# A two-layer decoder on eight cores: another order of the same steps on four engines

## The chip, the cores and the metric

The kernel runs on all 8 cores of one Trainium2 chip. A core computes 2 of the 16 sequences by itself; no core waits for another. The time is that of the slowest core, in microseconds (us) on the device, the median of 3 runs.

## The reference

Six stages follow each other, and behind each one the sum of its input and its result is layer-normalised: `x = layernorm(x + stage(x))`. With 128 tokens a sequence and a width of 256 they are:

0. causal self-attention, 16 heads of 16;
1. cross-attention to a context of 128 rows, 32 heads of 8, with a rotary turn by two positions per token;
2. a feed-forward of 1024 with a router: a softmax over 8 experts, the best two, and a low-rank term of each expert (rank 8) in both layers;
3. causal latent attention, 16 heads, whose keys and values come from a vector of 64, with rotary parts;
4. a second cross-attention like stage 1;
5. a gated feed-forward with weights rounded to -1, 0, 1 and activations rounded to 8 bits.

Every attention is `softmax(q k^T * scale) v` for each head, followed by an output product.

## The kernel before, in words

A **unit** is one stage for one of the core's two sequences: unit 2p is stage p for sequence 0, unit 2p+1 for sequence 1, so 12 units in all. The attention stages work on groups of 4 heads (4 groups in stages 0 and 3, 8 in stages 1 and 4), numbered in the names of steps. For group g the chain is: `S` on TensorE (scores of 4 heads into one of two PSUM banks, `S` L558; in the cross stages one product on 64 of the 128 rows, the lower half for even g and the upper for odd g, L583 to L586), `R` on VectorE (row maxima, L1086), `M` on VectorE (scores minus maxima, L1091), `X` on ScalarE (exponential, L866), `PT` on TensorE (4 transposes, L589), `PT` on ScalarE (two copies out of PSUM, L874), `PV` on TensorE (product with the values, L599), `PV` on ScalarE (a copy, L883), `PO` on TensorE (transpose back, L623) and `PO` on VectorE (division by the sums, L1120; named `PV` in the latent stage). Every buffer of this chain is double, so `S` of group g waits for `M` of g-2, `M` for `X` of g-2, `PV` for the division of g-2. A unit ends with `oT`, `y`, and on VectorE `y`, `stats`, `var`; GpSimd takes `var` to the power -1/2 (L1401), and VectorE's `xn` (L1158) writes the unit's output, on which `xT` of the unit two further on waits.

The other steps that matter here: `kx`, `kT`, `v`, `q`, `qT` make keys, values and queries of a cross unit, and GpSimd's `kT` (L1378) spreads the keys over 4 products of 1 us; `prep0` to `prep5` (L667) multiply weights of the latent stage ahead of time; `ru0` to `ru4` (VectorE, L1163) are the router's 19 tiny dependent instructions and four copies; `H`, `D`, `A`, `Y` are the routed feed-forward; `Q0` to `Q3` (L538, L1075, L1417) make 4 heads of latent queries each, on TensorE, ScalarE, VectorE and GpSimd in turn; `ternary0` to `ternary8` (L1108) round the weights of the last stage, 2048 columns a step, on VectorE; `wabs` and `wsum` find their mean. `warm0` and `warm1` (L467) are 6 and 5 products of ones whose result nobody reads.

The order of the work is written out by hand: the dictionary `ORDER` (L85) holds, for each of TensorE (PE), ScalarE (ACT), VectorE (DVE) and GpSimd (POOL), one text per unit. `order_of` (L160) reads a step's unit from its `>` signs, each of which moves it one unit on, and `walk` (L171) emits the steps in that order:

```python
for u, line in enumerate(ORDER[engine]):
    for name in line.split():
        ph, s = units[u + name.count(">")]
        order.append((ph, s, name.lstrip(">")))
```

So `>>kx` in the text of unit 0 is `kx` of unit 2. A step carries its own waits on semaphores, each engine runs its steps strictly in the order written, and where a step waits, everything behind it on that engine waits too. The DMA queue (SyncE, L396) has an order of its own; three of its transfers wait for computed steps: `lora_w1` for `prep1` (L431), the last stage's raw weights for `prep5` (L433), its biases for `y` of unit 7 (L437).

Of the kernel before, what the change touches and what calls it, by code (L numbers as in the profile page):

```python
# [50 lines left out]
class Phase:  # L51
# [15 lines left out]
    def at(self, name, s, k=None):  # L67
# [19 lines left out]
        "xT warm0 warm1 qk qkT v S0 >xT S1 >qk S2 >qkT PT0 S3 PV0 PT1 >v PO0 PT2 >S0 PV1 PV2 PT3 PO1 >S1 PV3 "  # L87
        "PO2 >S2 >PT0 PO3 >>kx >PV0 oT0 >PT1 y",
        ">kT S3 >v PT2 >xT PV1 PO0 >q PO1 PT3 PV2 PV3 >qT PO2 PO3 >S0 >S1 oT0 >>kx y",
        "PT0 S2 S3 PV0 PT1 prep0 PT2 PO0 >kT S4 S5 PV1 >v PV2 PT3 >xT PO1 S6 PO2 >q PT4 PV3 S7 PV4 >qT PT5 "  # L90
        "PO3 prep1 PT6 PO4 PV5 >S0 >S1 PV6 PT7 PO5 prep2 PV7 PO6 >PT0 PO7 >S2 >S3 >PV0 oT0 >PT1 y",
        "PO0 S4 S5 prep3 PV1 >xT PO1 PT2 PT3 >ru0 PV2 S6 S7 PT4 PO2 PT5 PV3 prep4 PO3 PV4 prep5 PO4 PV5 PT6 "
        "PT7 PO5 >zT PV6 PV7 PO6 PO7 >spread oT0 >H0 y",
        "H1 D0 >xT D1 >ru0 A Y >zT y",
        "spread H0 >xT wsum >down H1 >cT D0 >Q0 D1 >Q1 >S0 >Q2 >S1 >Q3 A Y y",
        "PT0 S2 PT1 >xT >down S3 PV0 PT2 PV1 >cT >Q0 PV2 >Q1 PT3 >S0 >Q2 PV3 >Q3 >S1 oT0 >S2 oT1 >>kx >PT0 y",
        "PT1 >kT S3 >v PV0 >xT PV1 >q PT2 PT3 PV2 >qT PV3 >S0 >S1 oT0 oT1 >>kx >PT0 >S2 >S3 y",
        "PT1 >kT PV0 PT2 S4 S5 PO0 PV1 >v >xT PO1 PV2 >q PT3 S6 S7 PO2 PT4 PV3 >qT PT5 PV4 >S0 >S1 PO3 PO4 "
        "PT6 PV5 PT7 PO5 PV6 PV7 >PT0 PO6 PO7 >S2 >S3 oT0 >PT1 >PV0 y",
        "PO0 PT2 S4 S5 PV1 PV2 PT3 PO1 S6 PO2 PT4 S7 PV3 PV4 PT5 PO3 PV5 PT6 PO4 PO5 PT7 PV6 >xqT PV7 PO6 PO7 "  # L100
        ">GV0 oT0 >GV1 >GV2 y",
# [4 lines left out]
        "xT qkT >xT sines X0 >qkT PT0 X1 X2 PV0 PT1 PT2 X3 PV1 PT3 >X0 PV2 PV3 >PT0 >X1 oT0",  # L106
        "PT1 >kT PV0 X2 >v >xT X3 PV1 PT2 PT3 PV2 PV3 >qT oT0",
        "X0 X1 PT0 X2 PT1 PV0 PT2 >kT PV1 X3 >v X4 PT3 >xT PV2 X5 PV3 PT4 prep0 X6 PV4 PT5 >qT prep1 PT6 PV5 "
        "X7 PT7 PV6 >X0 PV7 prep2 >PT0 >X1 oT0",
        "PV0 X2 PT1 PV1 X3 PT2 >xT X4 >ru0 PT3 prep3 X5 PV2 PT4 PV3 prep4 PT5 X6 PV4 prep5 X7 PT6 PV5 PT7 PV6 "  # L110
        "PV7 >zT oT0",
        "spread H0 H1 >xT D0 D1",
        "ru0 wabs0 wabs1 wabs2 zT spread >xT >down H0 >cT D0 H1 >Q0 D1",
        "Q1 Q2 Q3 X0 X1 PT0 >xT X2 >down PT1 >cT PT2 >Q0 X3 >Q1 PT3 >Q2 >Q3 oT0 >X0 oT1",
        "PT0 X1 PT1 >kT X2 >v >xT X3 PT2 PT3 >qT oT0 >X0 oT1",
        "X1 PT0 X2 PT1 >kT X3 PV0 PT2 >v PV1 >xT X4 PV2 PT3 X5 PT4 PV3 >qT PT5 PV4 X6 X7 PT6 PV5 PT7 >X0 PV6 "
        "PV7 >X1 >PT0 oT0",
        "PV0 PT1 X2 X3 PT2 PV1 PT3 X4 PV2 X5 PT4 PV3 X6 PV4 PT5 PV5 X7 PT6 PT7 PV6 >xqT PV7 oT0",
# [4 lines left out]
        "qk angles v xT R0 R1 M0 M1 >qk R2 M2 R3 M3 PO0 >R0 >v >M0 PO1 PO2 >>xT >R1 sines >M1 PO3 >>kx >R2 "  # L123
        ">M2 y stats var >R3 xn",
        "M3 PO0 >q PO1 PO2 PO3 >R0 >M0 >R1 >M1 y >>kx >R2 stats >M2 var >R3 >M3 xn",
        "PO0 R4 M4 PO1 R5 R6 PO2 M5 >q R7 M6 M7 PO3 PO4 >R0 >M0 PO5 >R1 >M1 PO6 PO7 >R2 >R3 >M2 >M3 y stats "
        "var >>xT >PO0 xn",
        "R4 M4 R5 M5 PO1 >ru0 >ru1 R6 >ru2 M6 PO2 >ru3 R7 PO3 M7 >ru4 PO4 PO5 PO6 PO7 >W0 y stats var xn",
        "zT W1 D0 >ru0 D1 A >ru1 >ru2 >ru3 >ru4 y stats var xn",
# [1472 lines left out]
```

## Time and profile before

| | us |
|---|---|
| three runs | 242.72, 242.74, 243.66 (median 242.74) |
| the profiled execution | 242.89 |
| its span, slowest core (core 5) | 240.8 |
| spans of the eight cores | 238.0 to 240.8 |
| busy on core 5: PE, DVE, ACT, POOL | 207.4, 169.3, 118.8, 64.0 |

The profile is of one execution. "Busy" is time with an instruction at work; a matmul's end is modelled, and matmuls overlap by 0.07 to 0.16 us. "PEclk" is the clock granted to TensorE, 1.00 for 2.4 GHz. A number in square brackets behind an instruction is the idle time of its engine before it, with what ended it.

### The profile page before, as it was taken

How to read it: one execution, taken by the hardware profiler on the slowest of the kernel's cores; microseconds unless marked ns; L12 is line 12 of the kernel's file. 1: busy time of each engine (PE TensorE's matmuls, PEld its weight loads, DVE VectorE, ACT ScalarE, POOL GpSimd, SP SyncE). 2: the span in 40 equal slices, each digit the busy share in tenths (PEclk: the TensorE clock that was granted, in tenths of full speed). 3: DMA queues.
4: the chain of work that ended last, by engine and by line, in shares of the span. 5: the costliest groups of instructions: out<-in, count | busy, mean ns of one | idle time of the engine just before them, and what ended most of it. 6: DMA issues, size and time to landing. Idle time of an engine off the chain costs nothing.

```text
span 240.8 us, 4322 instructions; the slowest of 8 cores (238.0 to 240.8 us)
## 1 busy us (share of the span) xinstructions
PE 207.4 (86%) x1448; PEld 140.4 (58%) x1448; DVE 169.3 (70%) x450; ACT 118.8 (49%) x289; POOL 64.0 (27%) x91
## 2 busy tenths in 40 slices
PE   3779999899999889889996988999989999882662
PEld 4423545475655449669984877889856545451140
DVE  0364577596579863584579467999789878968983
ACT  2033655355765584783525134244444676663440
POOL 3030503720801000231247322422451340304201
PEclk9985999999999999999999999999999999998557
DMA  5889999500050029300000000000001300000001
GB/s 93 213 224 327 347 234 318 163 3 0 3 174 0 4 90 275 162 0 3 0 0 5 0 0 3 0 0 0 3 0 61 140 0 3 0 3 0 1 0 44
DMA packets 9365, 17.43 MB, mean 72 GB/s; under 512 B 4256, under 2 KB 6560, under 8 KB 8320
## 3 DMA queue, kind: packets, MB, share of 16 engines
q1 hardware_dynamic: 9344, 17.16, 23.8%
q8 instruction: 12, 0.20, 0.3%
q14 instruction: 9, 0.07, 0.1%
HBM read 16.89 MB, written 0.26 MB: 71 GB/s over the span
## 4 chain that ended last, share of the span: by engine, by line
PE 63%; DVE 19%; issue 8%; ACT 6%; POOL 2%; DMA 1%; POOLq 0%; DVEq 0%; SPq 0%; ACTq 0%
PE bank L585 10%; PE bank L594 7%; PE bank L618 4%; DVE row_max L1088 4%; PE bank L663 4%; PE bank L723 3%; PE bank L613 3%; PE bank L554 3%; PE bank L550 2%; PE bank L493 2%; PE bank L580 2%; PE bank L625 2%; PE bank L758 2%; PE bank L641 2%; PE bank L725 1%
## 5 line engine op out<-in xcount | busy, mean ns | idle before, releaser
L1088 DVE TENSOR_REDUCE row_max<-bank 128x4 f32<-128x512 f32 x48 | 32.6, 686 | 11.8 <-PE bank L585 10.8
L880 ACT COPY probsT<-bank 128x256 f32<-128x256 f32 x96 | 31.1, 379 | 16.5 <-PE bank L594 16.2
L871 ACT ACTIVATE probs<-shifted 128x512 f32<-128x512 f32 x48 | 30.5, 639 | 15.3 <-DVE shifted L1096 15.0
L1096 DVE TENSOR_TENSOR shifted<-bank,row_max 128x512 f32<-128x512 f32 x48 | 32.6, 686 | 2.5
L585 PE MATMUL bank<-kdiag,qkT 64*128 64x512 f32 x80 | 32.2, 658 | 0.7 <-POOL kdiag L1389 0.4
L594 PE MATMUL bank<-ident,probs 128*128 128x128 f32 x192 | 29.9, 278 | 2.2 <-ACT probsT L880 1.6
L594 PEld LDWEIGHTS bank<-ident,probs 128*128 128x128 f32 x192 | 21.4, 141 | 9.5 <-ACT probs L871 4.5
L1404 POOL TENSOR_TENSOR rs<-var,minus_half 128x1 f32<-128x1 f32 x12 | 6.6, 548 | 66.7 <-DVE var L1156 66.7
L1131 DVE RECIPROCAL rec<-bank 128x4 f32<-128x4 f32 x48 | 8.5, 177 | 13.8 <-PE bank L625 9.9
L1389 POOL TENSOR_TENSOR kdiag<-qkT,cross_mask 128x512 f32<-128x512 f32 x16 | 16.1, 1038 | 0.0
L1421 POOL TENSOR_TENSOR kdiag<-kdiag 128x512 f32<-128x512 f32 x8 | 10.6, 1323 | 18.0 <-DVE kdiag L1083 9.8
L888 ACT COPY ov_sb<-bank 128x128 f32<-128x128 f32 x40 | 10.7, 269 | 8.5 <-PE bank L618 8.4
L618 PE MATMUL bank<-probsT,v_cross 128*32 128x128 f32 x256 | 13.6, 284 | 0.8 <-DVE o_sb L1133 0.6
L585 PEld LDWEIGHTS bank<-kdiag,qkT 64*128 64x128 f32 x80 | 8.9, 187 | 8.1 <-issue 6.4
L1133 DVE TENSOR_TENSOR o_sb<-bank,rec 128x32 f32<-128x32 f32 (+2 forms) x48 | 11.3, 236 | 1.7
L625 PE MATMUL bank<-ident,ov_sb 128*128 128x128 f32 x40 | 11.2, 296 | 1.0 <-ACT ov_sb L888 0.9
L618 PEld LDWEIGHTS bank<-probsT,v_cross 128*32 128x32 f32 x256 | 5.6, 108 | 10.6 <-issue 5.0
L863 ACT COPY kdiag<-bank 64x512 f32<-64x512 f32 x8 | 4.6, 579 | 12.2 <-PE bank L550 12.2
L820 ACT COPY xT<-bank 128x256 f32<-128x256 f32 x10 | 3.8, 377 | 13.4 <-PE bank L463 13.4
L625 PEld LDWEIGHTS bank<-ident,ov_sb 128*128 128x128 f32 x40 | 5.5, 140 | 7.7 <-ACT ov_sb L888 5.1
L893 ACT COPY oT<-bank 128x256 f32<-128x256 f32 (+1 forms) x10 | 4.6, 457 | 10.7 <-PE bank L641 10.7
L723 PE MATMUL bank<-xT,w_lora_w 128*128 128x128 f32 x64 | 9.8, 275 | 0.0
(206 smaller groups left out, 424.1 us busy)
## 6 DMA issues: line engine op xcount, KB each, us to landing
raw<-in_lat_o SPq DMA_DIRECT2D x1, 2048.0 KB, 18.0
w_lora_w<-in_lora_w SPq DMA_DIRECT2D x1, 1280.0 KB, 20.9
raw<-in_lat_kv SPq DMA_DIRECT2D x1, 1024.0 KB, 9.1
w_lora_w<-in_lat_q SPq DMA_DIRECT2D x1, 1024.0 KB, 12.3
w_lora_w<-in_lora_w SPq DMA_DIRECT2D x1, 1024.0 KB, 5.8
raw<-in_bit_gate SPq DMA_DIRECT2D x1, 1024.0 KB, 7.0
raw<-in_bit_val SPq DMA_DIRECT2D x1, 1024.0 KB, 11.9
raw<-in_bit_out SPq DMA_DIRECT2D x1, 1024.0 KB, 13.8
```

The source lines that it names most:

```text
L585: mm = pe.matmul(sbank[:, :], qkT[rows, s, g * 2 // ph.groups, :], keys.rearrange("p h t -> p (h t)"), start=not ph.causal, stop=True)
L594: mm = pe.transpose(pT_bank[j // 2][:, j % 2 * T:(j % 2 + 1) * T], probs[:, g % 2, j, :], ident[:, :])
L618: mm = pe.matmul(pv_bank[g % 2][OVW * j:OVW * (j + 1), 0:T], v[:, s, h * step:h * step + OVW], probsT[:, g % 2, j, :], start=True, stop=True)
L625: pe.transpose(pv_bank[g % 2][:, T:2 * T], ov_sb[:, g % 2, :], ident[:, :]).then_inc(sem["po_ps"], 1)
L723: pe.matmul(bank[q][:, f * T:(f + 1) * T], w["lora_w1"][:, c, cols], xT[:, s, c, :], start=(f == 0 and c == 0), stop=False, skip_group_che ...
L871: nc.scalar.activation(probs[:, g % 2, :, :], shifted[:, g % 2, :, :], ACT.Exp, scale=float(ph.scale)).then_inc(sem["p_exp"], 1)
L880: nc.scalar.copy(probsT[:, g % 2, 2 * j:2 * j + 2, :].rearrange("p h t -> p (h t)"), pT_bank[j][:, 0:2 * T]).then_inc(sem["pT_sb"], 1)
L888: nc.scalar.copy(ov_sb[:, g % 2, :], pv_bank[g % 2][:, 0:T]).then_inc(sem["ov_sb"], 1)
L1088: V.tensor_reduce(row_max[:, g % 2, :], s_bank[g % 2][:, :].rearrange("p (h t) -> p h t", h=HG), AX_X, ALU.max).then_inc(sem["row_max"], 1)
L1096: V.tensor_tensor(shifted[:, g % 2, :, :], s_bank[g % 2][:, :].rearrange("p (h t) -> p h t", h=HG), bc(row_max[:, g % 2, :], 2, T), ALU.su ...
L1133: V.tensor_tensor(o_sb[:, s, HG * g * dv:HG * (g + 1) * dv].rearrange("p (h d) -> p h d", h=HG), pv[:, :, 0:dv], bc(rec[:, g % 2, :], 2, d ...
L1389: P.tensor_tensor(kdiag[:, s, HG * g:HG * (g + 1), :], bc(qkT[:, s, 2 + chunk, :], 1, HG), bc(mask, 2, T), ALU.mult).then_inc(sem["k_diag" ...
```

## The change

Only the texts of `ORDER` differ. Each engine's steps are the same (295 on PE, 220 on ACT, 281 on DVE, 56 on POOL); no step, wait or buffer is added or removed. The diff, whole:

```diff
@@ -84,74 +84,74 @@
 
 ORDER = {
 "PE": [
-    "xT warm0 warm1 qk qkT v S0 >xT S1 >qk S2 >qkT PT0 S3 PV0 PT1 >v PO0 PT2 >S0 PV1 PV2 PT3 PO1 >S1 PV3 "
-    "PO2 >S2 >PT0 PO3 >>kx >PV0 oT0 >PT1 y",
-    ">kT S3 >v PT2 >xT PV1 PO0 >q PO1 PT3 PV2 PV3 >qT PO2 PO3 >S0 >S1 oT0 >>kx y",
-    "PT0 S2 S3 PV0 PT1 prep0 PT2 PO0 >kT S4 S5 PV1 >v PV2 PT3 >xT PO1 S6 PO2 >q PT4 PV3 S7 PV4 >qT PT5 "
-    "PO3 prep1 PT6 PO4 PV5 >S0 >S1 PV6 PT7 PO5 prep2 PV7 PO6 >PT0 PO7 >S2 >S3 >PV0 oT0 >PT1 y",
-    "PO0 S4 S5 prep3 PV1 >xT PO1 PT2 PT3 >ru0 PV2 S6 S7 PT4 PO2 PT5 PV3 prep4 PO3 PV4 prep5 PO4 PV5 PT6 "
-    "PT7 PO5 >zT PV6 PV7 PO6 PO7 >spread oT0 >H0 y",
+    "xT warm0 qk warm1 qkT v S0 >xT S1 >qk PT0 S2 PV0 >qkT PT1 S3 PV1 >v PT2 PO0 PO1 >S0 PT3 >S1 PV2 PV3 "
+    ">>kx PO2 >PT0 PO3 >S2 oT0 >PT1 >>kT y",
+    "S3 PV0 >v PT2 PO0 >xT PV1 >q PT3 PO1 PV2 PV3 >qT PO2 PO3 >S0 >S1 oT0 >>kx y",
+    "PT0 S2 S3 PV0 prep0 PT1 >kT S4 S5 PO0 >v PT2 PV1 >xT PT3 PV2 >q PO1 PO2 PT4 S6 S7 PV3 PV4 PT5 >qT "
+    "PO3 prep1 PO4 PT6 >S0 >S1 PV5 PV6 PT7 PO5 prep2 PV7 >PT0 PO6 PO7 >S2 >S3 oT0 >PT1 >PV0 y",
+    "PV1 S4 S5 PT2 PO0 prep3 >xT PT3 PV2 PO1 >ru0 S6 S7 prep4 PT4 PV3 PO2 prep5 PT5 PV4 PO3 PT6 >zT PO4 "
+    "PV5 PT7 PO5 PV6 PV7 PO6 PO7 >H0 oT0 >spread y",
     "H1 D0 >xT D1 >ru0 A Y >zT y",
-    "spread H0 >xT wsum >down H1 >cT D0 >Q0 D1 >Q1 >S0 >Q2 >S1 >Q3 A Y y",
-    "PT0 S2 PT1 >xT >down S3 PV0 PT2 PV1 >cT >Q0 PV2 >Q1 PT3 >S0 >Q2 PV3 >Q3 >S1 oT0 >S2 oT1 >>kx >PT0 y",
-    "PT1 >kT S3 >v PV0 >xT PV1 >q PT2 PT3 PV2 >qT PV3 >S0 >S1 oT0 oT1 >>kx >PT0 >S2 >S3 y",
-    "PT1 >kT PV0 PT2 S4 S5 PO0 PV1 >v >xT PO1 PV2 >q PT3 S6 S7 PO2 PT4 PV3 >qT PT5 PV4 >S0 >S1 PO3 PO4 "
-    "PT6 PV5 PT7 PO5 PV6 PV7 >PT0 PO6 PO7 >S2 >S3 oT0 >PT1 >PV0 y",
-    "PO0 PT2 S4 S5 PV1 PV2 PT3 PO1 S6 PO2 PT4 S7 PV3 PV4 PT5 PO3 PV5 PT6 PO4 PO5 PT7 PV6 >xqT PV7 PO6 PO7 "
-    ">GV0 oT0 >GV1 >GV2 y",
+    "spread H0 >xT >down H1 wsum >cT D0 >Q0 D1 >Q1 >S0 >Q2 >S1 >Q3 A >PT0 Y y",
+    "PT1 S2 PV0 >xT >down S3 PT2 PV1 PV2 >cT >Q0 PT3 >Q1 >S0 >Q2 PV3 >Q3 >S1 oT0 >S2 oT1 >>kx >PT0 y",
+    ">kT S3 >v PT1 >xT PV0 >q PT2 PV1 PT3 PV2 >qT PV3 >>kx >S0 >S1 oT0 oT1 >>kT >PT0 >S2 >S3 >PV0 y",
+    "PT1 >v S4 S5 PT2 PO0 PV1 PT3 >xT PV2 >q PO1 S6 S7 PO2 PT4 PV3 >qT PV4 PT5 PO3 PO4 >S0 >S1 PT6 PV5 "
+    "PT7 PO5 PV6 PV7 >PT0 PO6 PO7 >S2 >S3 oT0 >PT1 >PV0 y",
+    "PO0 PT2 S4 S5 PV1 PT3 PO1 PV2 S6 PO2 PT4 S7 PV3 PT5 PV4 PO3 PT6 PO4 PV5 PT7 PO5 >xqT PV6 PV7 PO6 "
+    ">GV0 PO7 >GV1 oT0 >GV2 y",
     "GV3 >xqT >GV0 >GV1 >GV2 >GV3 hT0 hT1 y",
     "hT0 hT1 y",
 ],
 "ACT": [
-    "xT qkT >xT sines X0 >qkT PT0 X1 X2 PV0 PT1 PT2 X3 PV1 PT3 >X0 PV2 PV3 >PT0 >X1 oT0",
-    "PT1 >kT PV0 X2 >v >xT X3 PV1 PT2 PT3 PV2 PV3 >qT oT0",
-    "X0 X1 PT0 X2 PT1 PV0 PT2 >kT PV1 X3 >v X4 PT3 >xT PV2 X5 PV3 PT4 prep0 X6 PV4 PT5 >qT prep1 PT6 PV5 "
-    "X7 PT7 PV6 >X0 PV7 prep2 >PT0 >X1 oT0",
-    "PV0 X2 PT1 PV1 X3 PT2 >xT X4 >ru0 PT3 prep3 X5 PV2 PT4 PV3 prep4 PT5 X6 PV4 prep5 X7 PT6 PV5 PT7 PV6 "
-    "PV7 >zT oT0",
-    "spread H0 H1 >xT D0 D1",
-    "ru0 wabs0 wabs1 wabs2 zT spread >xT >down H0 >cT D0 H1 >Q0 D1",
-    "Q1 Q2 Q3 X0 X1 PT0 >xT X2 >down PT1 >cT PT2 >Q0 X3 >Q1 PT3 >Q2 >Q3 oT0 >X0 oT1",
-    "PT0 X1 PT1 >kT X2 >v >xT X3 PT2 PT3 >qT oT0 >X0 oT1",
-    "X1 PT0 X2 PT1 >kT X3 PV0 PT2 >v PV1 >xT X4 PV2 PT3 X5 PT4 PV3 >qT PT5 PV4 X6 X7 PT6 PV5 PT7 >X0 PV6 "
-    "PV7 >X1 >PT0 oT0",
-    "PV0 PT1 X2 X3 PT2 PV1 PT3 X4 PV2 X5 PT4 PV3 X6 PV4 PT5 PV5 X7 PT6 PT7 PV6 >xqT PV7 oT0",
+    "xT qkT sines >xT X0 X1 PT0 PV0 PT1 >qkT X2 PV1 PT2 X3 PT3 >X0 PV2 PV3 >X1 >PT0 oT0",
+    "PT1 X2 >kT PV0 >v >xT PT2 X3 PV1 PT3 PV2 PV3 >qT oT0",
+    "X0 PT0 X1 PV0 X2 >kT PT1 X3 >v PT2 PV1 >xT PT3 PV2 X4 PT4 X5 PV3 prep0 PV4 PT5 X6 >qT X7 prep1 PT6 "
+    "PV5 PT7 >X0 PV6 PV7 prep2 >X1 >PT0 oT0",
+    "PT1 PV0 PV1 X2 PT2 X3 prep3 >xT PT3 >ru0 PV2 X4 prep4 X5 PT4 prep5 X6 PT5 PV3 PV4 X7 PT6 PV5 PT7 >zT "
+    "PV6 PV7 oT0",
+    "H0 spread H1 D0 >xT D1",
+    "ru0 wabs0 wabs1 zT wabs2 spread >xT >down H0 >cT D0 H1 >Q0 D1",
+    "Q1 Q2 Q3 X0 PT0 X1 PT1 >xT X2 >down PT2 >cT X3 >Q0 PT3 >Q1 >Q2 >Q3 oT0 >X0 oT1",
+    "X1 >kT X2 PT0 >v >xT PT1 X3 PT2 PT3 >qT oT0 >X0 oT1",
+    "X1 PT0 >kT PT1 PV0 X2 X3 PT2 >v >xT PV1 PV2 X4 X5 PT3 PT4 PV3 >qT PV4 X6 PT5 X7 PT6 PV5 PT7 >X0 PV6 "
+    "PV7 >PT0 >X1 oT0",
+    "PT1 PV0 X2 X3 PT2 PV1 PT3 X4 PV2 X5 PT4 PT5 PV3 PV4 X6 X7 PT6 PV5 PT7 >xqT PV6 PV7 oT0",
     "gate0 gate1 >xqT >gate0 >gate1 round0 round1 hT0 hT1",
     "round0 round1 hT0 hT1",
 ],
 "DVE": [
-    "qk angles v xT R0 R1 M0 M1 >qk R2 M2 R3 M3 PO0 >R0 >v >M0 PO1 PO2 >>xT >R1 sines >M1 PO3 >>kx >R2 "
-    ">M2 y stats var >R3 xn",
-    "M3 PO0 >q PO1 PO2 PO3 >R0 >M0 >R1 >M1 y >>kx >R2 stats >M2 var >R3 >M3 xn",
-    "PO0 R4 M4 PO1 R5 R6 PO2 M5 >q R7 M6 M7 PO3 PO4 >R0 >M0 PO5 >R1 >M1 PO6 PO7 >R2 >R3 >M2 >M3 y stats "
-    "var >>xT >PO0 xn",
-    "R4 M4 R5 M5 PO1 >ru0 >ru1 R6 >ru2 M6 PO2 >ru3 R7 PO3 M7 >ru4 PO4 PO5 PO6 PO7 >W0 y stats var xn",
-    "zT W1 D0 >ru0 D1 A >ru1 >ru2 >ru3 >ru4 y stats var xn",
-    ">down >norm W0 zT >Q0 >Q1 >xT W1 wsum >Q2 >R0 >M0 D0 >Q3 >R1 >M1 D1 A y stats var >R2 xn",
-    "M2 ternary0 PV0 >down >norm R3 M3 ternary1 >Q0 >Q1 PV1 ternary2 >Q2 PV2 >R0 PV3 >Q3 >M0 >ternary3 "
-    ">R1 >R2 >>kx >M1 >ternary4 >M2 y stats var >R3 xn",
-    ">ternary5 M3 PV0 >q PV1 PV2 PV3 >R0 >M0 >R1 >M1 >ternary6 >>kx >R2 >R3 >xT >M2 >ternary7 y >M3 stats "
-    ">ternary8 var >PO0 xn",
-    "R4 R5 PO1 M4 M5 >q R6 M6 PO2 R7 M7 >R0 PO3 >M0 PO4 PO5 >R1 >M1 PO6 PO7 >R2 >M2 >R3 >M3 y >PO0 stats "
-    "var >R4 >M4 >R5 >PO1 >M5 xn",
-    "PO2 R6 M6 >quant0 R7 PO3 M7 >quant1 >quant2 PO4 PO5 >quant3 PO6 PO7 >gate0 >gate1 >value0 y stats "
-    "var >value1 xn",
+    "xT qk angles v R0 M0 R1 M1 >qk R2 sines M2 R3 M3 PO0 PO1 >R0 >v >M0 >R1 >M1 PO2 >>kx PO3 >R2 >M2 y "
+    "stats var xn",
+    "R3 PO0 >xT M3 >q PO1 PO2 PO3 >R0 >M0 >R1 >M1 y >>kx >R2 >M2 >R3 >M3 stats var xn",
+    "R4 PO0 M4 R5 M5 PO1 >q PO2 R6 M6 R7 PO3 M7 PO4 >R0 >M0 PO5 >R1 >M1 PO6 PO7 >R2 >R3 >M2 >M3 y stats "
+    "var >R4 >PO0 xn",
+    "R5 M4 M5 PO1 >ru0 >ru1 R6 R7 M6 M7 PO2 >ru2 >ru3 PO3 PO4 PO5 PO6 PO7 >ru4 y >zT stats var >>>xT xn",
+    "W0 W1 D0 >ru0 D1 xT A >ru1 >ru2 >ru3 >ru4 y stats var xn",
+    ">down >norm W0 >Q0 zT W1 >Q1 D0 >Q2 >R0 D1 >M0 >Q3 >R1 A >M1 y stats var >R2 xn >M2 >PV0 wsum",
+    "ternary0 R3 >down >norm M3 >Q0 PV1 PV2 >Q1 ternary1 >R0 >Q2 >M0 PV3 >Q3 ternary2 >R1 >R2 >>xT >>kx "
+    ">M1 >M2 >ternary3 y stats var >R3 xn",
+    "M3 ternary4 >q PV0 PV1 >ternary5 PV2 PV3 >>kx >R0 >M0 >R1 >M1 >ternary6 >R2 >ternary7 >R3 >ternary8 "
+    ">M2 >M3 y stats var >R4 xn",
+    "PO0 R5 M4 M5 >q PO1 R6 PO2 R7 M6 M7 PO3 >R0 PO4 >R1 >M0 PO5 >M1 PO6 PO7 >R2 >M2 >R3 >M3 y >PO0 stats "
+    ">R4 >M4 >PO1 >R5 var >M5 >R6 xn",
+    "PO2 >quant0 R7 M6 M7 >quant1 PO3 >quant2 PO4 >quant3 PO5 PO6 PO7 >gate0 >gate1 >value0 y stats var "
+    ">value1 xn",
     ">quant0 >quant1 >quant2 >quant3 hidden1 hscale0 >gate0 >gate1 >value0 hscale1 >value1 >hidden1 "
-    "round0 round1 >hscale0 >hscale1 >round0 y >round1 stats var xn",
+    "round0 round1 >hscale0 >hscale1 >round0 >round1 y stats var xn",
     "y stats var xn",
 ],
 "POOL": [
     "qkT >qkT v >v >>kx var",
-    ">qT >q >kT >>kx var",
-    ">q >kT >qT var",
+    ">q >kT >qT >>kx var",
+    ">qT >q >kT var",
     ">xT var",
     "D0 D1 >xT var",
-    ">down >norm >Q0 >Q1 >Q2 D0 >Q3 D1 >vl var",
-    ">down >norm >Q0 >vl >Q1 >Q2 >Q3 >>kx var",
-    ">q >kT >qT >>kx var",
-    ">q >kT var",
-    "qT >residual >hidden0 var",
-    ">residual >hidden0 var",
+    ">down >norm >Q0 >Q1 >vl >Q2 D0 D1 >Q3 var",
+    ">down >norm >Q0 >Q1 >vl >Q2 >>kx >Q3 var",
+    ">q >kT >>kx >qT var",
+    ">q >kT >qT var",
+    ">residual var",
+    ">residual hidden0 >hidden0 var",
     "var",
 ],
 }
```

## Rows read from the trace of the kernel before

**Rows 1.** Cores: span and mean granted clock.

```profile
core 5: 240.8 us, clock 0.953
...
core 7: 238.0 us, clock 0.985
```

**Rows 2.** Page: TensorE's clock in 40 slices of 6 us; the chain's shares.

```profile
PEclk9985999999999999999999999999999999998557
...
PE 63%; DVE 19%; issue 8%; ACT 6%; POOL 2%; DMA 1%; POOLq 0%; DVEq 0%; SPq 0%; ACTq 0%
```

**Rows 3.** Windows: length, then busy PE, PEld, DVE, ACT, POOL; PEclk, DMA, GB/s.

```profile
73.00:94.00 21.00, 19.18 (x165) 11.79 (x164) 13.47 (x54) 14.20 (x38) 1.16 (x2) 1.00 0.24 74
...
138.00:163.00 25.00, 22.88 (x173) 19.98 (x171) 20.33 (x37) 9.06 (x24) 7.84 (x11) 1.00 0.00 1
...
180.00:203.00 23.00, 21.90 (x166) 12.87 (x165) 19.71 (x49) 13.97 (x41) 5.99 (x7) 1.00 0.15 53
```

**Rows 4.** Timeline of the first weights' DMA issue, and the DMA view's time to landing.

```profile
1.65 0.64 SPq L410 DMA_DIRECT2D w_self<-in_self_qkv  x1
```

```profile
w_self<-in_self_qkv SPq DMA_DIRECT2D x1, 512.0 KB, 5.9
```

**Rows 5.** Timeline of PE, core 5: the warm products, `qk` of unit 0, `qk` of unit 1.

```profile
4.07 3.72 PE L472 MATMUL bank<-ones 128*128 128x128 f32 x22
7.72 1.96 PE L493 MATMUL bank<-w_self,xT 128*128 128x512 f32 x4
...
18.11 3.78 PE L493 MATMUL bank<-w_self,xT 128*128 128x512 f32 x4
```

**Rows 6.** Timeline of PE, core 6: `qk` of unit 1.

```profile
19.66 1.98 PE L493 MATMUL bank<-w_self,xT 128*128 128x512 f32 x4
```

**Rows 7.** Page: costliest groups (busy us, mean ns; idle before): `R` and `M`.

```profile
L1088 DVE TENSOR_REDUCE row_max<-bank 128x4 f32<-128x512 f32 x48 | 32.6, 686 | 11.8 <-PE bank L585 10.8
...
L1096 DVE TENSOR_TENSOR shifted<-bank,row_max 128x512 f32<-128x512 f32 x48 | 32.6, 686 | 2.5
```

**Rows 8.** Timeline of PE, unit 2: `S4` with `S5`, then `S6` alone.

```profile
54.25 1.13 PE L585 MATMUL bank<-kdiag,qkT 64*128 64x512 f32 x4
...
57.57 1.12 PE L585 MATMUL bank<-kdiag,qkT 64*128 64x512 f32 x2
```

**Rows 9.** Timeline of PE: `PV3` of unit 1, then `S0` with `S1` of unit 2.

```profile
44.00 0.43 PE L618 MATMUL bank<-probsT,v_self 128*32 128x128 f32 x8 [0.55 <-DVE o_sb L1133]
...
45.55 1.22 PE L585 MATMUL bank<-kdiag,qkT 64*128 64x512 f32 x4 [0.41 <-POOL kdiag L1389]
```

**Rows 10.** Timeline of PE, unit 3: `PO2` and `PT7`.

```profile
81.53 0.33 PE L625 MATMUL bank<-ident,ov_sb 128*128 128x128 f32 x1 [0.70 <-ACT ov_sb L888]
...
87.47 0.63 PE L594 MATMUL bank<-ident,probs 128*128 128x128 f32 x4 [0.39 <-ACT probsT L880]
```

**Rows 11.** Timeline of PE: `A` and `Y` of unit 5, `cT` of unit 7.

```profile
129.95 1.95 PE L747 MATMUL bank<-kdiag,w_lora_w 128*64 128x256 f32 x16 [1.46 <-DVE kdiag L1083]
132.42 3.72 PE L758 MATMUL bank<-w_lora_w,qkT 128*128 128x256 f32 x16 [0.52 <-DVE kdiag L1235]
...
144.82 0.41 PE L535 MATMUL bank<-ident,c_sb 128*128 128x128 f32 x2 [0.30 <-DVE c_sb L1072]
```

**Rows 12.** Timeline of POOL: `hidden0` of unit 10, then `var` of unit 9.

```profile
218.40 1.27 POOL L1434 TENSOR_TENSOR kdiag<-kdiag 128x512 f32<-128x512 f32 x1 [9.61 <-ACT kdiag L942]
219.62 0.55 POOL L1404 TENSOR_TENSOR rs<-var,minus_half 128x1 f32<-128x1 f32 x1
```

**Rows 13.** Timeline of DVE: two of `angles`' instructions; source view of L1117, `ternary2`, `5`, `8` (ns).

```profile
11.84 0.17 DVE L995 SCALAR_TENSOR_TENSOR ang<-turns,ang 128x8 f32<-128x8 f32 x1
12.04 1.05 DVE L998 TENSOR_SCALAR ang<-ang 128x8 f32<-128x8 f32 x1
```

```profile
L1117 DVE TENSOR_SCALAR w_self<-raw x3: 1208/1218/1892, 152.4 to 184.2; 128x2048 bf16<-128x2048 f32 x3
```

**Rows 14.** Timeline of POOL, unit 8: the four spreads of the keys.

```profile
172.44 4.03 POOL L1389 TENSOR_TENSOR kdiag<-qkT,cross_mask 128x512 f32<-128x512 f32 x4
```

## The prediction

> **What bounds the kernel now.** I read the cores first. The slowest, core 5, spans 240.8 us, the fastest, core 7, 238.0 [rows 1]. They run the same program, so up to 2.8 us hang on a core's luck at the two ends, above all on TensorE's clock: in the slices it is full but for a dent near 20 us and the last stage [rows 2]. The chain that ended last lies to 63% on TensorE and to 19% on VectorE [rows 2]. The windows show how tight that is: TensorE is busy 22.88 of 25 us in the latent stage and 21.90 of 23 in the second cross stage, but 19.18 of 21 in unit 3. VectorE is not far behind: 20.33 and 19.71 in the first two [rows 3]. So what a new order can bring is (a) the few tenths that TensorE waits at single steps, (b) score products that run beside each other, (c) the low clock. And it can lose wherever VectorE is made to do the less urgent thing first.
>
> No step is added or removed, so no duration falls away. The sum below is a walk of the new texts of the four engines with the old durations, unit by unit, with the idle time of TensorE kept as account. It is made against the profiled execution, 242.89, which is 0.15 above the median 242.74.
>
> **The change part by part.**
>
> *Start, 0.* `warm1` goes behind `qk` of unit 0. `qk` can't use the place: its weights are issued at 1.65 and take 5.9 to land [rows 4], so 7.55, and it starts at 7.72 already [rows 5]. `warm1` then fills the gap behind `qk` in which TensorE waits for copies. What may change is the clock: `qk` of unit 0 took 1.96, the same four products of unit 1 on core 5 took 3.78 [rows 5], on core 6 1.98 [rows 6]. Bounds: one such `qk` either way, -1.8 to +1.8. I take 0, as I can't say which stretch the clock would pick; both ends are kept, the lower as a rival. `angles` waits behind `qk` on VectorE as before.
>
> *Units 0 to 2, -0.4.* The self stage now issues `S2`, `S3` after `PT0`, `PT1`, which matches VectorE's `R0 M0 R1 M1`: a maximum takes 0.69 and the subtraction behind it as much again [rows 7], so one group costs VectorE 1.4 and `PT0` needs only the first. The two waits of the hand-over, 0.55 at `PV3` of unit 1 and 0.41 at `S0` of unit 2 [rows 9], mostly go: GpSimd's and VectorE's work for the cross unit is asked for earlier (`>>kT` moves into unit 0). Of these 0.96 I give back 0.5 for `PT3` of unit 1, which by the new VectorE order stands behind `xn` of unit 0. Bounds: 0 and -0.96.
>
> *Unit 2, -1.05.* `S6` and `S7` become neighbours. They use the upper and lower half of TensorE's rows: `S4` with `S5`, four products, took 1.13; `S6` alone, two products, took 1.12 [rows 8]. A pair side by side so costs 1.13 rather than 2.24; less an overlap of 0.07, 1.05. Cost: `S7` needs `M5` sooner, which VectorE has just done (`R5 M5` stand ahead of `q`). Bounds: 0 (if TensorE then waits for `M5`) and -1.1. Unit 9's `S6` and `S7` stay apart.
>
> *Unit 3, -0.5.* VectorE now does `R6 R7 M6 M7 PO2` ahead of `ru2 ru3`. In the old order four steps of this stretch wait, 0.39, 0.70, 0.15 and 0.39 in sum 1.63, the longest at `PO2`, one at `PT7` [rows 10]: their work stood behind the router's tiny instructions. By my walk the waits at `PT` go (-1.5) and two of 0.5 come: `PV4`, as `PO2` on VectorE is behind four 0.69 steps, and `PO6`, as ScalarE's `PV6` is behind `zT`. The router's copies end later, but `D0` is the first to need them. Bounds: -1.5 and +0.3.
>
> *Units 5 and 6, -1.5.* This is the largest term. `A` waits 1.46 and `Y` 0.52 on VectorE, and `cT` 0.30 [rows 11]. `D0`, `D1` were VectorE's behind `R0 M0` and `Q3`; now they come ahead of them, `wsum` goes to the end of the unit and `zT`, `W1` earlier: -0.6 of `A`'s wait (the rest stays, as `>R1` is still ahead of `A`). `PT0` of unit 6 (0.6 of TensorE) moves into the wait between `A` and `Y`: -0.45. `PV2` ahead of `cT` and `xT` earlier: -0.45. A new wait of 0.2 at `Q1` is inside this. GpSimd's `D0 D1` ahead of `Q3` cost nothing: its queue is idle here between `Q` steps. Bounds: 0 and -2.3, the sum of the three waits.
>
> *Units 6 to 9, -0.2.* VectorE is the tighter engine here. `R4`, `R5`, `R6` of the next unit come earlier, and `ternary1` to `8` are spread otherwise. Gains about 0.8, new waits at `PO3` and `PT6` of unit 9 about 0.6 (`PV3` on ScalarE behind `PT5`). Bounds: -1 and +1.
>
> *Last stage, -0.2.* GpSimd did `hidden0` of unit 10, 1.27, ahead of `var` of unit 9, 0.55 [rows 12]; now `var` stands ahead of it, but `y` of unit 10 stands behind `>round1` on VectorE, which takes 0.15 back. Bounds: -0.6 and +0.3.
>
> SyncE's three waiting transfers (after `prep1`, `prep5`, `y` of unit 7) are all released slightly earlier. ScalarE's `wabs2` goes behind `zT` and delays the copy for `spread` by about 1.2, but `xT` and `H0` cover it; without that cover it would cost 1.2.
>
> **Sum**: 0 - 0.4 - 1.05 - 0.5 - 1.5 - 0.2 - 0.2 = -3.85; 242.89 - 3.85 = 239.04, less 0.15, so **238.9**.
>
> **A rule against it.** Row first: `ternary` takes 1.21 alone, and 1.89, at the most of the three shown, beside a GpSimd addition [rows 13]; of two `angles` instructions of the same small size one takes 0.17, the next, beside GpSimd's spread of keys, 1.05 [rows 13]. In the new order `ternary5` comes beside unit 8's four spreads, a run of 4.03 [rows 14]. I put 0.2 to 0.9 for it into the units 6 to 9: the `angles` rows show VectorE getting in between two spreads, about 1 us apart.
>
> The Trainium skill, "SBUF — State Buffer", section "Who interferes with whom", calls the port pair of VectorE and GpSimd an exclusive lock: the loser stands still for the other's whole instruction. The two rows agree, each with a loss of about one GpSimd instruction. By that rule the two steps of VectorE which newly meet GpSimd lose 0.67 and 0.88 at the most, of which some 0.9 would reach the end, and the sum would be 239.8 (an estimate).
>
> **The rivals.**
>
> *A, the low clock goes as well: 237.1.* For: `warm1` now keeps TensorE busy behind `qk`, just ahead of the dent, and core 6 has `qk` of unit 1 at 1.98 [rows 6], core 7 a mean clock of 0.985 and 2.8 less span [rows 1]. Against: TensorE now stands idle for about 1 us ahead of the weights' landing at 7.55, where `warm1` was (10 of the 22 matmuls that end at 7.79 [rows 5]). Price: 3.78 - 1.98 = 1.8 from 238.9. Chance 0.13.
>
> *B, VectorE eats the gains: 242.3.* For: 20.33 of 25 busy [rows 3]; the new text puts `xn` straight behind `var` in two more units, so VectorE stands still for GpSimd's 0.55 [rows 12] and two hand-overs, some 0.7 each (estimate), where it did a maximum before. Then the pair in unit 2 and the shorter wait of `A` stay (-1.05 - 0.6 = -1.65), the rest is spent: +1.4 of the standing and -0.2: 242.74 - 0.45, so 242.3. Against: 63% of the chain lies on TensorE, 19% on VectorE [rows 2]. Chance 0.15.
>
> *C, slower than before: 243.2.* One mechanism: `ternary5` of unit 7 is held for GpSimd's whole run of spreads, 4.03 [rows 14], not for one of them; the run starts some 0.4 ahead of it by my walk. Then 3.6 go, and all behind it on VectorE (`PV2`, `PV3`, `kx`, `R0`) come late to `oT0` of unit 7, for which TensorE has no cover. With 0.67 for `ternary1` beside `Q1`'s addition [rows 13] 4.3 are lost: 238.9 + 4.3. It decides from 3.85 of added wait on. Against: the `angles` rows [rows 13]. Chance 0.08.
>
> That the change does nothing is excluded: 148 of TensorE's 295 steps and 167 of VectorE's 281 stand elsewhere.
>
> **How the numbers follow.** 0.5% of 242.74, about what a measurement of this kernel can tell from no change, is 1.2: faster is below 241.5, slower above 243.95. My forecast (237.5 to 241.2 with the bounds of the single terms, which will not all fall on one side) has 0.62 and lies in faster; A 0.13, faster; B 0.15, of which 0.02 faster, 0.12 same and 0.01 slower; C 0.08, half same, half slower; 0.02 for a stall that I don't see, slower. So faster 0.77, same 0.16, slower 0.07. The range takes in A but for its far end and half of B: 236.5 to 242.2.
>
> **What would show it.** Right: `S6` and `S7` of unit 2 as four products in 1.13; the wait ahead of `A` under 0.9 and `PT0` of unit 6 between `A` and `Y`; the waits of unit 3 under 1.2 in sum; `y` of unit 9 some 3.6 earlier against `y` of unit 0. Wrong: a low clock over `qk` of unit 0; `PT`, `PV` or `oT0` in units 6 to 9 waiting over 1 us on VectorE; `ternary5` over 2 us; waits of `S` on `M` in unit 2. If `y` of unit 9 comes no earlier but the time falls, the gain is one of the ends, and the walk is wrong.

## The result, and the profile after

The changed kernel takes 240.6 us (median of 4 runs, 240.22 to 241.04) beside 243.12 of the kernel before: a ratio of 0.9893, 95% interval [0.9858, 0.9929]. So it is faster by 1.1%; 238.9 were forecast, with 236.5 to 242.2 as the range. For the last experiment below, e12_tail_warm, there is no ratio: in six of its eight executions two or four cores ran at a lower granted clock than the others (cores 6 and 7 in the profiled one, 0.89), so two times are left, and its rows are of the other cores.

The profiled execution took 241.04. Its cores, to be read against [rows 1]:

```profile
core 0: 238.9 us, clock 0.953
core 1: 233.8 us, clock 0.965
...
core 5: 238.2 us, clock 0.953
...
core 7: 237.1 us, clock 0.957
```

Before, the eight cores lay within 2.8 us; now they lie within 5.1. Five of them end at 233.8 to 235.2, 2.8 us or more ahead of the first core before. The time is that of the slowest, and core 0 came down to 238.9 only. The page shows TensorE's clock and the chain as in [rows 2]: the dent near 20 us is still there, and DMA's share of the chain rose from 1% to 3%.

```profile
PEclk9995899999999999999999999999999999999557
...
PE 60%; DVE 20%; issue 9%; ACT 4%; POOL 3%; DMA 3%; SPq 0%; POOLq 0%; DVEq 0%; ACTq 0%
```

The same three windows as in [rows 3], the first moved by one us, with the same columns:

```profile
72.00:93.00 21.00, 19.40 (x167) 12.32 (x167) 14.00 (x56) 12.55 (x36) 1.16 (x2) 1.00 0.38 130
138.00:163.00 25.00, 23.34 (x170) 20.46 (x170) 20.59 (x42) 8.61 (x21) 8.97 (x11) 1.00 0.00 1
180.00:203.00 23.00, 22.64 (x181) 13.34 (x179) 19.86 (x51) 15.47 (x46) 5.95 (x7) 1.00 0.15 53
```

TensorE is denser in each: 19.40 for 19.18, 23.34 for 22.88, 22.64 for 21.90. Moved along with the work, to start at 137.3 and 177.5, the last two give 23.34 and 22.64 as well. To see where the time went, cut both traces of core 5 at the starts of TensorE's `y`, each of which closes a unit:

| stretch on core 5 | before | after | change | forecast |
|---|---|---|---|---|
| start to `y` of unit 0 | 36.77 | 37.82 | +1.05 | 0, less a share of -0.4 |
| to `y` of unit 2 | 35.60 | 33.97 | -1.63 | -1.45 in all with that share |
| to `y` of unit 3 | 20.94 | 20.16 | -0.78 | -0.5 |
| to `y` of unit 6 | 68.65 | 68.21 | -0.44 | -1.5 |
| to `y` of unit 9 | 54.71 | 53.41 | -1.30 | -0.2 |
| to the end of the span | 24.13 | 24.63 | +0.50 | -0.2 |
| sum | 240.8 | 238.2 | -2.60 | -3.85 |

From `y` of unit 0 to `y` of unit 9 the kernel before takes 179.83 to 179.90 on its eight cores, the changed one 175.71 to 175.75. That is -4.15 against a forecast of -3.65, and it repeats to some 0.05 us, so one execution settles what an edit does to a stretch of the middle. Of what was won there, 1.55 were lost at the two ends of core 5. At the start, TensorE's rows of core 0, then of core 6, answer to [rows 5, 6]:

```profile
4.43 2.77 PE L472 MATMUL bank<-ones 128*128 128x128 f32 x12
8.30 3.70 PE L493 MATMUL bank<-w_self,xT 128*128 128x512 f32 x4 [1.10 <-DMA w_self<-in_self_qkv]
11.84 1.28 PE L472 MATMUL bank<-ones 128*128 128x128 f32 x10
...
20.67 3.78 PE L493 MATMUL bank<-w_self,xT 128*128 128x512 f32 x4
```

```profile
8.14 2.13 PE L493 MATMUL bank<-w_self,xT 128*128 128x512 f32 x4
...
17.99 1.98 PE L493 MATMUL bank<-w_self,xT 128*128 128x512 f32 x4
```

With `warm1` gone from ahead of it, TensorE stands idle for 1.10 until the weights land, and `qk` of unit 0 runs at half pace: 3.70, where 1.96 was seen in [rows 5]. So it does on five cores (3.70 to 3.75); one has 2.96, two 1.96 and 2.13. Cores 0, 5 and 7 are hit again at `qk` of unit 1 (3.78, 3.78 and 3.10) and start `y` of unit 0 at 38.6, 37.8 and 36.4; the cores that were slow once at the most do so at 33.5 to 34.4.

### The profile page after: what moved, and what is told of

Its sections match the earlier page's. It is cut to its first block, busy times and chain, and to the rows that moved or that the text cites. A ratio compares the mean times of both kernels' runs of the same rounds, so it can differ in the third digit from the quotient of the medians.

```text
span 238.9 us, 4317 instructions; the slowest of 8 cores (233.8 to 238.9 us)
## 1 busy us (share of the span) xinstructions
PE 206.4 (86%) x1441; PEld 141.1 (59%) x1448; DVE 169.8 (71%) x450; ACT 119.0 (50%) x289; POOL 66.5 (28%) x91
## 4 chain that ended last, share of the span: by engine, by line
PE 60%; DVE 20%; issue 9%; ACT 4%; POOL 3%; DMA 3%; SPq 0%; POOLq 0%; DVEq 0%; ACTq 0%
PE bank L585 10%; PE bank L594 8%; PE bank L618 4%; PE bank L663 4%; PE bank L493 3%; PE bank L723 3%; DMA w_self<-in_self_qkv 3%; PE bank L550 3%; PE bank L554 3%; POOL kdiag L1389 2%; PE bank L580 2%; PE bank L625 2%; DVE row_max L1088 2%; DVE shifted L1096 2%; PE bank L613 2%
## 5 line engine op out<-in xcount | busy, mean ns | idle before, releaser
L594 PE MATMUL bank<-ident,probs 128*128 128x128 f32 x192 | 30.6, 283 | 0.6 <-ACT probs L871 0.5
L585 PE MATMUL bank<-kdiag,qkT 64*128 64x512 f32 x80 | 30.0, 653 | 0.9 <-POOL kdiag L1389 0.4
L594 PEld LDWEIGHTS bank<-ident,probs 128*128 128x128 f32 x192 | 21.9, 143 | 10.7 <-issue 4.9
L1389 POOL TENSOR_TENSOR kdiag<-qkT,cross_mask 128x512 f32<-128x512 f32 x16 | 17.1, 1101 | 0.0
L1421 POOL TENSOR_TENSOR kdiag<-kdiag 128x512 f32<-128x512 f32 x8 | 11.8, 1478 | 13.7 <-DVE kdiag L1083 9.2
L1030 DVE TENSOR_TENSOR qk<-bank,w_self 128x512 f32<-128x512 f32 x2 | 1.4, 690 | 14.4 <-PE bank L493 14.4
L625 PE MATMUL bank<-ident,ov_sb 128*128 128x128 f32 x40 | 10.6, 289 | 0.5 <-ACT ov_sb L888 0.4
L1389 POOL TENSOR_TENSOR kdiag<-qkT,self_mask 128x512 f32<-128x512 f32 x4 | 4.1, 1041 | 24.4 <-ACT qkT L834 24.4
L550 PE MATMUL bank<-qcT,w_cat 128*128 128x128 f32 x64 | 8.8, 281 | 1.1 <-issue 0.7
```

The lines of the kernel that those rows point to most:

```text
L550: mm = pe.matmul(front[:, j * T:(j + 1) * T], w_cat[:, HG * g + j, 0:128], qcT[:, s, :], start=True, stop=True)
L585: mm = pe.matmul(sbank[:, :], qkT[rows, s, g * 2 // ph.groups, :], keys.rearrange("p h t -> p (h t)"), start=not ph.causal, stop=True)
L594: mm = pe.transpose(pT_bank[j // 2][:, j % 2 * T:(j % 2 + 1) * T], probs[:, g % 2, j, :], ident[:, :])
L625: pe.transpose(pv_bank[g % 2][:, T:2 * T], ov_sb[:, g % 2, :], ident[:, :]).then_inc(sem["po_ps"], 1)
L1389: P.tensor_tensor(kdiag[:, s, HG * g:HG * (g + 1), :], bc(qkT[:, s, 2 + chunk, :], 1, HG), bc(mask, 2, T), ALU.mult).then_inc(sem["k_diag" ...
L1421: P.tensor_tensor(qT[s][:, HG * g:HG * (g + 1), :], rope_a[:, g % 2, :, :], rope_b[:, g % 2, :, :], ALU.add).then_inc(sem["q_rot"], 1)
```

## The experiments

The first four have several executions each, beside others of the kernel before; the next six have one profiled execution each and are read by stretches from `y` to `y` (medians over the cores); the last two have several again. "..." in a diff marks what is left out. Some steps of the last stage come up here: `quant0` to `quant3` on VectorE scale a unit's input to 8 bits, `xqT` and `GV` on TensorE transpose it and multiply it by the gate and value weights, `hidden0` on GpSimd multiplies half of the gate by its value, and `hT` transposes the result.

**e1_warm1_ahead**

```diff
-    "xT warm0 qk warm1 qkT v S0 ...
+    "xT warm0 warm1 qk qkT v S0 ...
```

> The changed kernel with one step put back: warm1 ahead of qk of unit 0, as before. Theory (the idle TensorE ahead of qk drops its clock, and this start eats the missing gain): qk of unit 0 at 1.96 to 2.1 on every core instead of 3.7 on five of eight, the stretch from y of unit 0 to y of unit 9 unchanged at 175.8, the slowest core's span 235.5 to 237.5 and the time 238.0 to 239.5. Rival (which cores are slow at the start is chance, or comes of the other moves in units 0 and 1): the time stays at 240.6, with two cores of eight still 3 us behind.

238.24 us, ratio 0.9821 [0.98, 0.9842]; the spans lie at 234.7 to 236.3, the middle at 175.75. The theory holds. TensorE on core 7, the slowest:

```profile
4.59 4.61 PE L472 MATMUL bank<-ones 128*128 128x128 f32 x22
9.04 1.88 PE L493 MATMUL bank<-w_self,xT 128*128 128x512 f32 x4
...
18.63 3.45 PE L493 MATMUL bank<-w_self,xT 128*128 128x512 f32 x4
```

`qk` of unit 0 is at 1.88 to 2.10 on all eight cores; that of unit 1 is slow on seven (3.26 to 3.66), but no core pays twice, and the spread between the cores falls from 5.1 to 1.6.

**e2_before_warm1_behind**

```diff
-    "xT warm0 warm1 qk qkT v S0 ...
+    "xT warm0 qk warm1 qkT v S0 ...
```

> The kernel before with this one move alone: warm1 behind qk of unit 0. Theory (clock): qk of unit 0 at about 3.7 on several cores, on some of them qk of unit 1 as well; the time 244.5 to 246 against 243.1. Rival (other moves or chance): 243.1, no more than 0.5 off.

Ratio 1.0039 [0.9998, 1.0081]: less than expected, and at the edge of what the interval can tell from nothing. The spread shows what happened: `y` of unit 0 starts at 32.6 to 38.5 over the cores, where it started at 34.2 to 36.8 before. Core 7, the last one:

```profile
7.71 3.75 PE L493 MATMUL bank<-w_self,xT 128*128 128x512 f32 x4 [0.59 <-DMA w_self<-in_self_qkv]
...
19.72 3.78 PE L493 MATMUL bank<-w_self,xT 128*128 128x512 f32 x4
```

Two cores were slow at the first `qk` (3.17 and 3.75) and again at the second; four were slow at neither (2.48 at the most) and came out ahead of every core before. The move makes a lottery of eight draws, and the slowest draw counts. By the ratio it costs 0.95 us here, where undoing it in the changed kernel (e1) brought 2.4; why the price differs isn't shown.

**e3_warm_both** and **e4_warm_gaps**

```diff
-    "xT warm0 qk warm1 qkT v S0 >xT ...
+    "xT warm0 warm1 qk warm2 qkT v S0 >xT ...              (e3)
+    "xT warm0 warm1 qk warm2 qkT warm3 v S0 warm4 >xT ...  (e4)
...
-                    for _ in range((6, 5)[k]):
+                    for _ in range((6, 5, 5, 2, 4)[k]):
```

> The changed kernel with warm1 ahead of qk of unit 0 and five more products of ones behind it. Theory (clock, idle time after qk counts too): the low stretch near 17 to 23 shrinks or goes on most cores, spans of 233 to 236, the time 236 to 238.5. Rival (only the place ahead of qk counts): as e1_warm1_ahead, 238.0 to 239.5. Rival (chance): 240.6.

> As e3_warm_both, with 2 more products of ones ahead of v and 4 ahead of xT of unit 1, in the two other waits of TensorE in the first 18 us. Theory (clock): no low stretch before 200 us on any core, y of unit 0 near 33 on all of them, the time 235.5 to 237.5. Rival (the low stretch comes of something else than waits): no better than e3_warm_both, or up to 0.5 worse where the added products delay v or xT.

e3: 238.64, ratio 0.9828 [0.9807, 0.985], no better than e1; `qk` of unit 1 is still slow on six cores (3.20 to 3.68). The rival is right there: five products behind the first `qk` alone don't save the second. e4: 237.29, ratio 0.9788 [0.9762, 0.9814]. TensorE on core 0:

```profile
7.78 1.88 PE L493 MATMUL bank<-w_self,xT 128*128 128x512 f32 x4
...
14.51 1.16 PE L472 MATMUL bank<-ones 128*128 128x128 f32 x8
17.38 1.99 PE L493 MATMUL bank<-w_self,xT 128*128 128x512 f32 x4
```

With the waits ahead of `v` and of `xT` of unit 1 filled as well, `qk` of unit 1 takes 1.98 or 1.99 on every core, and again on every core of e11 and e12, which have the same start; `y` of unit 0 starts at 33.0 to 34.9. The dent came of the waits ahead of it taken together, and products that nobody reads remove it.

**e5_S6_S7_apart**

```diff
-    ... PO1 PO2 PT4 S6 S7 PV3 PV4 PT5 >qT "
+    ... PO1 PO2 S6 PT4 PV3 S7 PV4 PT5 >qT "
```

> The changed kernel with S6 and S7 of unit 2 apart again (PT4 and PV3 between them, S6 ahead of PT4). Theory (the pair runs on both halves of TensorE's rows at once): S6 and S7 at 1.12 each, the stretch from y of unit 1 to y of unit 2 0.6 to 1.05 longer than 23.00. Rival (unit 2 got shorter by its other moves, and TensorE would wait for M5 either way): no more than 0.2 longer.

`y` of unit 1 to `y` of unit 2 takes 24.33 for 23.01, +1.32. In the changed kernel the pair stands as one entry of four products in 1.13 (shown below); here, on core 5, it is two:

```profile
59.66 1.12 PE L585 MATMUL bank<-kdiag,qkT 64*128 64x512 f32 x2
...
61.65 1.12 PE L585 MATMUL bank<-kdiag,qkT 64*128 64x512 f32 x2
```

That is the 1.05 of the forecast, and a little more: of the rest some 0.2 are `PV3` and `PV4`, which took 0.65 side by side and take 0.43 and 0.42 apart.

**e6_D0_D1_back**

```diff
# DVE, unit 5
-    ... >Q1 D0 >Q2 >R0 D1 >M0 >Q3 >R1 A >M1 ...
+    ... >Q1 >Q2 >R0 >M0 D0 >Q3 >R1 D1 A >M1 ...
# POOL, unit 5
-    ... >vl >Q2 D0 D1 >Q3 var",
+    ... >vl >Q2 D0 >Q3 D1 var",
```

> The changed kernel with D0 and D1 of unit 5 back behind M0 and R1 on VectorE, and D1 behind Q3 on GpSimd, as before. The step as predicted (D0, D1 ahead shorten the wait of A by 0.6): A waits 0.6 longer than 1.64. Rival (A waits for VectorE's Q3, whose result shares A's bank, and not for D0 or D1): A waits no longer, 1.3 to 1.6; Y waits for D1 and A on VectorE and GpSimd instead, 0 to 0.9 after PT0; unit 5 changes by -0.3 to +0.9.

Unit 5 gets shorter, 28.75 for 29.18. `A` on core 5 waits less, not more:

```profile
125.03 1.95 PE L747 MATMUL bank<-kdiag,w_lora_w 128*64 128x256 f32 x16 [1.21 <-DVE kdiag L1083]
127.49 3.72 PE L758 MATMUL bank<-w_lora_w,qkT 128*128 128x256 f32 x16
```

`A` waits for L1083, `Q3` of unit 6, which reads the bank that `A` writes; `D0` and `D1` ahead of `Q3` on VectorE only hold it up. The move that was to bring 0.6 cost 0.43.

**e7_S2_before_A**

```diff
-    ... >S1 >Q3 A >PT0 Y y",
-    "PT1 S2 PV0 >xT >down ...
+    ... >S1 >Q3 >S2 A >PT0 Y y",
+    "PT1 PV0 >xT >down ...
```

> The changed kernel with S2 of unit 6 ahead of A of unit 5 on TensorE. Theory (A's wait for VectorE's Q3 is there whatever TensorE does, and S2, which needs M0 alone, fits into it): the wait ahead of A falls from 1.64 to 0.3 to 0.6, the stretch from y of unit 4 to y of unit 6 is 0.8 to 1.3 shorter than 54.05. Rival (S2 itself waits for M0 as long, so A comes later): no change or up to 0.7 longer.

`S2` fits: the wait ahead of `A` falls to 0.36 in two parts. But `y` of unit 4 to `y` of unit 6 takes 55.56 for 54.05, 1.5 more. Behind `PV0` of unit 6, TensorE on core 0 and on core 7:

```profile
134.45 0.44 PE L463 MATMUL bank<-ident,xs 128*128 128x128 f32 x2 [1.21 <-DVE xs L1160]
...
136.54 1.92 PE L580 MATMUL bank<-kT,kdiag 128*128 128x128 f32 x8
```

```profile
133.02 0.44 PE L463 MATMUL bank<-ident,xs 128*128 128x128 f32 x2 [1.21 <-DVE xs L1160]
...
135.10 1.05 PE L580 MATMUL bank<-kT,kdiag 128*128 128x128 f32 x8
```

`xT` of unit 7 waits for `xn` of unit 5, which hangs on `A` and `Y` and came no earlier; without `S2` in between, that wait grew from 0.24 to 1.21. On core 0 and six others the next products then ran at half pace (1.92 for 1.05), on core 7 not. The windows of both show it, core 0 first, with the columns of [rows 3]:

```profile
133.30:140.30 7.00, 5.39 (x27) 4.93 (x28) 5.54 (x17) 2.33 (x8) 1.95 (x5) 0.76 0.00 0
```

```profile
131.80:138.80 7.00, 5.10 (x38) 4.40 (x37) 5.90 (x17) 2.42 (x9) 1.95 (x5) 1.00 0.00 0
```

A granted clock of 0.76 against 1.00. On core 7, at full clock, `y` of unit 4 to `y` of unit 6 takes 53.91: the wait was moved rather than removed, for a gain of 0.14, and the low clock cost the other seven about 1.65. That is neither what was expected of the theory nor of its rival. The length of a wait alone doesn't decide on the clock. In the changed kernel `A` waits 1.64 on all eight cores, and a window of the same length around that wait, on core 5, has as little work and the full clock:

```profile
127.50:134.50 7.00, 5.36 (x35) 4.13 (x34) 3.61 (x7) 2.95 (x5) 3.28 (x3) 1.00 0.00 0
```

In e7 a second wait, 0.46 at `down` of unit 7, stands right behind the first. Core 7 had both waits and kept its clock, so what decides isn't shown.

**e8_PO2_early**

```diff
-    ... >ru1 R6 R7 M6 M7 PO2 >ru2 >ru3 ...
+    ... >ru1 R6 PO2 R7 M6 M7 >ru2 >ru3 ...
```

> The changed kernel with PO2 of unit 3 ahead of R7, M6, M7 on VectorE. Theory (PV4's wait of 0.87 in unit 3 is the price of PO2's place behind four steps of 0.69): PV4's wait under 0.2, y of unit 2 to y of unit 3 0.4 to 0.8 shorter than 20.16. Rival (the wait only moves on to zT of unit 4, which waits for the router's ru3, or to PT6 and PT7): 0 to 0.3 shorter.

20.15 for 20.16: nothing. `PV4` no longer waits, but the step behind it does, on core 5:

```profile
82.16 0.43 PE L618 MATMUL bank<-probsT,v_cross 128*32 128x128 f32 x8
83.85 0.33 PE L625 MATMUL bank<-ident,ov_sb 128*128 128x128 f32 x1 [1.27 <-ACT ov_sb L888]
```

`PO3` now waits 1.27 for `PV3` on ScalarE, which stands there behind `X6` and `PT5`. The rival named the right kind, though not this step.

**e9_ternary5_later**

```diff
-    ... PV0 PV1 >ternary5 PV2 PV3 >>kx >R0 >M0 >R1 >M1 >ternary6 ...
+    ... PV0 PV1 PV2 PV3 >>kx >R0 >M0 >R1 >M1 >ternary5 >ternary6 ...
```

> The changed kernel with ternary5 behind M1 of unit 8 on VectorE, away from GpSimd's four spreads of the keys. Rival C as predicted (all behind ternary5 stands still for the whole run of spreads): unit 7 3 us or more shorter. Theory (only single instructions collide: ternary5 loses 0.65 and the spreads 1.0): ternary5 1.2 to 1.3 instead of 1.87, the spreads 4.0 to 4.4 instead of 5.01, y of unit 6 to y of unit 8 0 to 0.5 shorter than 38.56.

`y` of unit 6 to `y` of unit 8 takes 39.34 for 38.56, longer by 0.8, with `ternary5` at 1.22 and the spreads at 4.03 again. TensorE of core 5 shows the price:

```profile
179.91 1.72 PE L585 MATMUL bank<-kdiag,qkT 64*128 64x512 f32 x4 [0.39 <-DVE shifted L1096]
```

In the changed kernel the same pair, `S4` and `S5` of unit 8, took 1.13 without a wait. Rival C is refuted: without `ternary5`, unit 7 gets 0.25 shorter and not 3. The theory's stretch is missed as well, as a later `ternary5` holds up `M2` and `M3` of unit 8 and costs 1.04 there. The collision is real, but what its loss alone costs the time isn't isolated by this run; in unit 7 it can be 0.25 at the most.

**e10_PT0_back**

```diff
-    ... >Q3 A >PT0 Y y",
-    "PT1 S2 ...
+    ... >Q3 A Y y",
+    "PT0 PT1 S2 ...
```

> The changed kernel with PT0 of unit 6 back behind y of unit 5. Theory (PT0 fills the wait for A's result on VectorE): Y waits 0.4 to 0.6 again and y of unit 4 to y of unit 6 is 0.4 to 0.6 longer than 54.05. Rival (PT0 in that place delays Y as much as it saves later): no change within 0.15.

`y` of unit 4 to `y` of unit 6 takes 55.79 for 54.05, +1.74, more than either said. Core 5:

```profile
127.79 3.72 PE L758 MATMUL bank<-w_lora_w,qkT 128*128 128x256 f32 x16 [0.52 <-DVE kdiag L1235]
...
131.78 0.60 PE L594 MATMUL bank<-ident,probs 128*128 128x128 f32 x4
133.48 0.66 PE L594 MATMUL bank<-ident,probs 128*128 128x128 f32 x4 [1.10 <-ACT probs L871]
```

`Y` waits 0.52 again, as in [rows 11], so `y` of unit 5 comes no earlier for having `PT0` behind it. The 0.60 of `PT0` come on top, and 1.10 because `PT1`, now directly behind it, waits for `X1`, which ScalarE does after the copies of `PT0`. That second part belongs to the new neighbour, not to the place: before, `S2` stood between `PT0` and `PT1`. The place itself was worth about 0.6, for 0.45 of the forecast.

**e11_combined**

```diff
# start as in e4, D0 and D1 as in e6; POOL, unit 10
-    ">residual hidden0 >hidden0 var",
+    "hidden0 >residual >hidden0 var",
# unit 3: PE, ACT, DVE
-    ... PO3 PT6 >zT PO4 PV5 PT7 ...
+    ... PO3 PT6 PO4 PV5 >zT PT7 ...
-    ... prep5 X6 PT5 PV3 PV4 X7 ...
+    ... prep5 PV3 X6 PT5 PV4 X7 ...
-    ... R6 R7 M6 M7 PO2 >ru2 ...
+    ... R6 PO2 R7 M6 M7 >ru2 ...
```

> The changed kernel with what the other runs point to: the products of ones of e4_warm_gaps; D0 and D1 as in e6_D0_D1_back; hidden0 of unit 10 on GpSimd ahead of the residual, so that it runs beside xn and quant0 instead of quant2; and in unit 3 PO2 early on VectorE as in e8_PO2_early, now with ScalarE's PV3 ahead of X6 and PT5, and zT of unit 4 behind PV5 on TensorE. Theory: y of unit 4 to y of unit 5 28.75 as in e6_D0_D1_back; quant2 of unit 11 at 0.54 instead of 1.29 and y of unit 9 to y of unit 10 0.3 to 0.7 shorter than 15.15 (a cost of hidden0 beside quant2 alone); y of unit 2 to y of unit 3 0.4 to 1.0 shorter than 20.16; the time 235.3 to 236.5, under e4_warm_gaps at 237.3. Rival (each of these waits only moves on): stretches unchanged, hidden0 slows xn and quant0 as much as quant2, time 237.0 to 237.5.

237.16, ratio 0.9757 [0.9733, 0.978]: faster than both kernels, and beside e4 (0.9788 [0.9762, 0.9814]) no sure gain. Unit 5 is at 28.75 as in e6. Unit 3 stays at 20.19 with the waits at `PT6` and `PV5` now, and `y` of unit 9 to `y` of unit 10 at 15.16. The rival is right in both. VectorE on core 6:

```profile
213.20 1.34 DVE L1160 TENSOR_SCALAR xs<-z,mv,rs 128x256 f32<-128x256 f32 x1
...
215.60 0.35 DVE L1267 TENSOR_SCALAR rot_a<-xs,q 128x256 f32<-128x256 f32 x1
```

`hidden0` now slows `xn` (1.34 for 0.42) instead of `quant2` (0.35 for 1.11).

**e12_tail_warm**

```diff
# start as in e4, D0 and D1 as in e6
-    "GV3 >xqT >GV0 >GV1 >GV2 >GV3 hT0 hT1 y",
+    "GV3 warm5 >xqT >GV0 >GV1 >GV2 >GV3 warm6 hT0 hT1 y",
...
+                    if k >= 5:
+                        pe.wait_ge(sem["z_ready"], phases[5].at("z_ready", 0, -1))
-                    for _ in range((6, 5)[k]):
+                    for _ in range((6, 5, 5, 2, 4, 15, 11)[k]):
```

> The changed kernel with the products of ones of e4_warm_gaps at the start, D0 and D1 as in e6_D0_D1_back, and 15 and 11 products of ones in TensorE's two long waits of the last stage, ahead of xqT of unit 11 (4.6) and ahead of hT0 of unit 10 (3.2). Theory (the low clock of the last stage comes of these two waits, as the one of the start did): GV of unit 11 at 0.6 instead of 1.06 each, y of unit 10 and of unit 11 at about 1.0 instead of 1.87 and 1.45, the time 235.6 to 236.6 against 237.3 of e4_warm_gaps, of which 0.4 are D0 and D1. Rival (TensorE's pace there is hidden behind VectorE's chain, or the added products delay xqT): 236.7 to 237.3.

The wait in the diff keeps the added products off their bank until VectorE has read `y` of unit 9 out of it. The two times are 236.97 and 237.47: not to be told from e11. On core 0 the products of `GV` and the last `y` did get faster, `y` of unit 10 did not:

```profile
215.11 1.90 PE L786 MATMUL bank<-w_self,xqT 128*128 128x512 bf16 x7 [0.46 <-ACT xqT L939]
...
222.72 1.86 PE L656 MATMUL bank<-w_self,oT 128*128 128x256 bf16 x8 [0.22 <-ACT oT L955]
...
226.18 1.03 PE L656 MATMUL bank<-w_self,oT 128*128 128x256 bf16 x8 [0.37 <-ACT oT L955]
```

In the changed kernel `GV` of unit 11 took 3.59 (eight products; one of the eight has no record here). From `y` of unit 9 to `y` of unit 11 it takes 17.96 to 17.99 on cores 0 to 5, where e4 takes 18.13 to 18.45, so TensorE's pace there isn't wholly hidden behind VectorE. Whether these 0.15 to 0.5 us reach the time stays open.

## Why the prediction was right, and where it was not

The direction and the cause of the gain were right: a denser TensorE from unit 0 to unit 9. The time was 1.7 above the forecast, though the middle brought 0.5 more than forecast. That the middle came so close is in part luck: units 5 and 6 fell 1.06 short and units 6 to 9 brought 1.10 more, for reasons that have nothing to do with each other. Of the signs named in the prediction, the pair in 1.13 and the earlier `y` of unit 9 came; the wait ahead of `A` under 0.9 (1.64) and the waits of unit 3 under 1.2 (1.28) did not, and one sign of being wrong came, the low clock over `qk` of unit 0. Rows of the changed kernel on core 5, TensorE:

```profile
45.19 0.48 PE L618 MATMUL bank<-probsT,v_self 128*32 128x128 f32 x8 [0.33 <-DVE o_sb L1133]
...
46.74 1.22 PE L585 MATMUL bank<-kdiag,qkT 64*128 64x512 f32 x4 [0.36 <-POOL kdiag L1389]
...
60.22 1.13 PE L585 MATMUL bank<-kdiag,qkT 64*128 64x512 f32 x4
...
83.68 0.43 PE L618 MATMUL bank<-probsT,v_cross 128*32 128x128 f32 x8 [0.87 <-DVE o_sb L1133]
...
85.33 0.42 PE L703 MATMUL bank<-ident,zcat 128*96 128x128 f32 x2 [0.41 <-DVE zcat L1205]
...
129.28 1.95 PE L747 MATMUL bank<-kdiag,w_lora_w 128*64 128x256 f32 x16 [1.64 <-DVE kdiag L1083]
131.16 0.66 PE L594 MATMUL bank<-ident,probs 128*128 128x128 f32 x4
131.74 3.72 PE L758 MATMUL bank<-w_lora_w,qkT 128*128 128x256 f32 x16
```

- *Start, taken as 0: this step failed.* It cost 1.05 on core 5 and 2.65 on core 0 (`y` of unit 0 at 38.61 for 35.96). The bound of +1.8 had the right mechanism, a `qk` at low clock, but was set at one such `qk`; three cores paid at both, two of them in full. The idle time that the prediction held against rival A (about 1 by its words, 1.10 on core 0) was the cause: e1 undoes this step alone, `qk` of unit 0 is at full pace on all cores again, and the time is 238.24. Why some cores paid twice isn't shown.
- *Unit 2's pair, -1.05*: right. One entry of 1.13 above, and +1.32 when it is undone (e5).
- *Units 0 to 2 in sum*: -1.63 from `y` of unit 0 to `y` of unit 2, for -1.45. The reason given for the -0.4 failed, though: the two waits that were mostly to go are still there, 0.33 at `PV3` of unit 1 (0.55 before) and 0.36 at `S0` of unit 2 (0.41), and the wait at `PT3` that was to cost 0.5 did not come.
- *Unit 3, -0.5*: -0.78. The wait at `PV4` came as forecast, 0.87 for 0.5; the second one came at `zT`, 0.41, not at `PO6`. That VectorE's order was the price is wrong, though: e8 and e11 show the wait going from engine to engine with the stretch at 20.15 to 20.19. What sets its length was not settled: the waits fell by 0.35 only, from 1.63 to 1.28, and the stretch by 0.78.
- *Units 5 and 6, -1.5: failed, -0.44.* `A`'s wait was put down to `D0` and `D1`; it is for `Q3`, as L1083 in [rows 11] already said, and it grew to 1.64, +0.18 where -0.6 was forecast. The move cost 0.43 (e6). The other two parts were right: with `PT0` between `A` and `Y`, `Y` waits no more (0.52 before), and of the waits of `cT` (0.30) and `xT` of unit 7 (0.67) only 0.24 at `xT` is left, with 0.29 new at `Q1`. Not forecast were 0.17 at a `Q` of unit 6 and 0.12 more at its `down`.
- *Units 6 to 9, -0.2*: -1.30. The new waits at `PO3` and `PT6` of unit 9 were right (0.39 and 0.36, for 0.6 in sum). The gains were undersized: `xT` of unit 9 had waited 0.56, `PV5` 0.64, `PT7` 0.45, `PT2` 0.29 and `S6` 0.30, and all of it went, while 0.32 at `xT` of unit 8 and 0.25 at `kT` of unit 9 are new. `S0` and `S1` of unit 9, which had taken 2.16 one behind the other, now overlap in part, in 1.49. This is read from the rows; no run undoes a single move here.
- *Last stage, -0.2: failed, +0.50.* That `var` would no longer stand behind `hidden0` was right, and `xn` of unit 9 starts 2.01 behind VectorE's `y` for 2.38. But `hidden0` then met `quant2`. VectorE, then GpSimd, of core 5:

```profile
218.22 1.11 DVE L1267 TENSOR_SCALAR rot_a<-xs,q 128x256 f32<-128x256 f32 x1
```

```profile
217.92 1.26 POOL L1434 TENSOR_TENSOR kdiag<-kdiag 128x512 f32<-128x512 f32 x1
```

  The instruction takes 0.35 by itself, as in e11 above, so it lost 0.76; with the 0.37 won at `xn` that makes +0.39, and `y` of unit 9 to `y` of unit 10 did take 15.19 for 14.79. The collision was priced nowhere, although the prediction weighed this very effect for `ternary5`. No run moves `hidden0` to where it meets neither instruction.
- *Rival A*: the reverse of what happened. *Rival B*: its mechanism came, its price did not. VectorE's `xn` of units 0 and 1, put straight behind `var`, waits 0.67 each for GpSimd on core 5, where it had not waited; the row is that of unit 0. `y` of unit 0 to `y` of unit 2 got shorter all the same, and the 0.20, 0.16 and 0.38 that `xn` had waited in units 2, 7 and 9 are gone.

```profile
40.98 0.41 DVE L1160 TENSOR_SCALAR xs<-z,mv,rs 128x256 f32<-128x256 f32 x1 [0.67 <-POOL rs L1404]
```

- *Rival C*: refuted by e9. The collision behind it is there, VectorE and GpSimd of core 5:

```profile
170.54 1.87 DVE L1117 TENSOR_SCALAR w_self<-raw 128x2048 bf16<-128x2048 f32 x1
```

```profile
170.29 5.01 POOL L1389 TENSOR_TENSOR kdiag<-qkT,cross_mask 128x512 f32<-128x512 f32 x4
```

  `ternary5` lost 0.65 and the spreads 0.98 against 4.03 in [rows 14]: each side stood still about once for the other, and VectorE went on between two spreads, as the `angles` rows had it. The Trainium skill, "SBUF — State Buffer", section "Who interferes with whom", has, for VectorE's instructions in a mode of two ports, whichever of the two engines issues first holding the ports for a whole instruction while "the other fully blocks". These two rows agree with it, and so does 1.11 for 0.35 beside `hidden0`. VectorE never lost a whole instruction of GpSimd, as the prediction read [rows 13], but about what was left of one when it began: 0.65 of some 0.75 at `ternary5`, 0.76 of 0.96 beside `hidden0`, and 0.67 of 0.81 at the step of 1.89 in [rows 13], beside an addition of 1.26. What the loss costs the time was 0.25 at the most at `ternary5` (e9) and, by the sum above, about 0.75 at `quant2`.

## What to carry to other kernels

An order that is denser on the average can still lose it at one gap: look at what each step that moves leaves behind it, and fill a wait that can't be removed with products that nobody reads, above all ahead of the first big product. Where eight cores run apart and the slowest counts, price the worst draw of a step, not the usual one. And before a wait is costed, read which line ends it: it named `Q3`, while the argument moved `D0` and `D1`.

## What the hardware showed that was not expected

- Behind a wait of 1.21 us in the middle of a busy stretch TensorE fell to its lower clock on seven cores of eight (e7), behind one of 0.70 to 1.29 ahead of `qk` of unit 0 on five of the six cores of the changed kernel that had it. Waits as long left it alone elsewhere: 1.64 ahead of `A` on all eight cores of the changed kernel, 1.27 ahead of `PO3` in e8. So a wait can cost the clock, but its length alone doesn't tell whether it will. With the places at the start filled with products, both `qk` ran at full pace on all eight cores (e4).
- A stretch of 175 us repeats within some 0.05 us on all cores of an execution and within 0.1 us in every kernel that left it alone (175.71 to 175.79), so the differences between cores come almost entirely from what lies ahead of `y` of unit 0 and from the last stage.
- A wait that is taken away at one step came back at a later one in three of the edits (e7, e8, unit 3 in e11), and the collision of `hidden0` came back at the next instruction that it met (e11).
